# GpSimd weighs and sums the gathered expert rows between its own gathers: a Trainium2 kernel of four macaron layers

## The chip, the core and the metric

The kernel runs on one core of a Trainium2 chip. A core has five engines with queues of their own: TensorE (PE in the profile, its weight loads PEld), VectorE (DVE), ScalarE (ACT), GpSimd (POOL) and SyncE (SP), which here issues the plain DMAs. The metric is the device time of one launch in microseconds, the median of several runs; less is better.

## The reference

Four batches of 1024 tokens with 256 features go through four macaron layers: half a feed-forward part, attention, half a feed-forward part, each behind a layer norm and added to the input. Attention and feed-forward differ from layer to layer. What the change touches is the feed-forward of the last layer, a product-key mixture of experts:

```
h = (x @ W_in.T).reshape(B, T, H, HD)                        # H = 8 heads, HD = 32
top_a_s, top_a_i = top_k(einsum('bthd,hsd->bths', h, keys_a), K)     # K = 16 of 128
top_b_s, top_b_i = top_k(einsum('bthd,hsd->bths', h, keys_b), K)
...
top_scores, top_pos = top_k(prod_s_flat, K)                  # the best 16 of the sums
top_weights = softmax(top_scores)
sel_v = expert_v[top_expert_idx]                             # 16 rows of 32 floats per token and head
activation = sigmoid(einsum('bthd,d->bth', h, u_shared))[..., None]
weighted_v = einsum('bthk,bthkd->bthd', top_weights, sel_v)
merged = (activation * weighted_v).reshape(B, T, Dm)
out = layernorm(merged @ W_out.T) * ln_w + ln_b
```

It is run twice in each batch, before and after a fixed Gaussian attention: eight product-key layers in all, numbered 0 to 7.

## The kernel before, in words

A batch lies in SBUF as 8 tiles of 128 tokens. `program` writes the stages out one after the other for all engines; `end_stage` lets SyncE, ScalarE, VectorE and TensorE meet at the end of each stage, but not GpSimd, which runs on its own through the whole program. Every stage waits step by step: `stepper` makes VectorE wait for the semaphore of its own last instruction.

The order is: EARLY and LATE of batch 0 (nine stages: `coupling_ffn`, `attention` variant 0, `coupling_ffn`, `expert_ffn`, `attention` variant 1; then `expert_ffn`, `lora_ffn`, `attention` variant 2, `lora_ffn`). Then, for each batch b: `choose_experts` for all 8 tiles (layer 2b), `finish_experts` of layer 2b-1 and the store of batch b-1, the load and EARLY of batch b+1, `finish_experts` of layer 2b for six tiles, `gaussian_attention` for five tiles, `choose_experts` for five tiles (layer 2b+1), the last two tiles' finish, the rest of the Gaussian attention, `choose_experts` for three tiles, and LATE of batch b+1. The last batch has no next one, so no EARLY and LATE beside its gathers.

`choose_experts` (L1404) finds the 16 best experts of each token and head on VectorE: `choose(i)` for one tile, some 220 small instructions (L1513 to L1523 the searches for maxima and indices, L1528 to L1532 two table lookups of four tensor_tensor operations over 2048 elements and two sums), which end with the 128 indices of each token in `expert` (L1571) and the weights in `wt` (L1579). GpSimd's part (L1455) is a loop over groups n: a group is two heads of one tile, 32 gathers of 128 rows of 128 bytes by indirect DMA into one of five buffers `got` (L164 to L176). A tile has 4 groups, a layer 32, the program 256. The first gather of a tile waits for `indices_ready`; the first of a group waits until the group five back has been summed (`rows_used`).

`weigh` (L178) is VectorE's: it waits for the 32 gathers of a group, multiplies 128 x 1024 elements by the weights in place (L189) and sums 16 rows each with a tensor_reduce into `merged` (L192), which frees the buffer. Where in VectorE's program these pairs stand is set by a clock that runs while the program is written: `pass_time` adds estimated times of stages and of plan entries, and writes a weighing as soon as the group should have landed (`GROUP_US` 40.3, `LAND_US` 8.0). `finish_experts` (L1594) first writes all weighings still missing, then TensorE transposes `merged` (L1637) and projects.

Of the kernel before, what the change touches and what calls it, by code (L numbers as in the profile page):

```python
# [8 lines left out]
ALU = mybir.AluOpType  # L9
ACT = mybir.ActivationFunctionType  # L10
AX = mybir.AxisListType
# [44 lines left out]
FLIGHT = ("indices_ready", "gathered0", "gathered1", "gathered2", "gathered3", "gathered4", "rows_weighed", "rows_used",  # L56
          "stage_done", "stage_open", "loaded")
SLOTS = 5
# [4 lines left out]
GROUP_US = 40.3  # L63
LAND_US = 8.0
WEIGH_US = 3.2
PLAN_US = (318.0, 316.0, 465.0)


class Core:
# [6 lines left out]
    def __init__(self, nc, ctx, a):  # L76
# [8 lines left out]
        def sb(name, shape, dt=F32):  # L85
            return ctx.enter_context(nc.sbuf_tensor(name, shape, dt))
# [20 lines left out]
        self.merged = sb("merged", [P, T, D])  # L107
        self.vkeep = sb("vkeep", [P, D])

    def open(self, block):  # L110

        self.block, self.stages_done = block, 0
        self.loads = 0
        self.chosen = self.weighed = 0
        self.allowed = GPT * T
        self.landed = []
        self.clock = self.pool_free = 0.0
# [46 lines left out]
    def gather(self, pool, n):  # L164

        s, slot = self.sem, n % SLOTS
        i, part = n // GPT % RING, n % GPT
        if part == 0:
            pool.wait_ge(s["indices_ready"], n // GPT + 1)
        if n >= SLOTS:  # L170
            pool.wait_ge(s["rows_used"], n - SLOTS + 1)
        for j in range(RG):
            col = RG * part + j
            pool.indirect_dma_start(self.got[slot][:, j, :], None, self.a["L3_ffn_expert_v"],  # L174
                                    bass.IndirectOffsetOnAxis(self.expert[:, i, col:col + 1], 0))\
                .then_inc(s[f"gathered{slot}"], 16)  # L176

    def weigh(self, dve):  # L178

        n, s = self.weighed, self.sem  # L180
        self.weighed += 1
        self.clock = max(self.clock, self.landed[n]) + WEIGH_US
        i, t, part = n // GPT % RING, n // GPT % T, n % GPT
        rows = self.got[n % SLOTS][:, :, :]
        hs = slice(HG * part, HG * part + HG)
        dve.wait_ge(s[f"gathered{n % SLOTS}"], 16 * RG * (n // SLOTS + 1))
        if n:
            dve.wait_ge(s["rows_used"], n)
        dve.tensor_tensor(rows, rows, self.wt[:, i, hs, :].rearrange("p h k -> p (h k)").unsqueeze(2)  # L189
                          .broadcast_to([P, RG, HD]), ALU.mult).then_inc(s["rows_weighed"], 1)  # L190
        dve.wait_ge(s["rows_weighed"], self.weighed)
        dve.tensor_reduce(self.merged[:, t, HD * HG * part:HD * HG * (part + 1)].rearrange("p (h d) -> p h d", d=HD),  # L192
                          rows.rearrange("p (h k) d -> p h d k", k=KP), AX.X, ALU.add).then_inc(s["rows_used"], 1)

    def sent(self):

        for _ in range(GPT):
            self.pool_free = max(self.pool_free, self.clock) + GROUP_US
            self.landed.append(self.pool_free + LAND_US)

    def pass_time(self, dve, us):

        self.clock += us
        while self.weighed < min(len(self.landed), self.allowed) and self.clock >= self.landed[self.weighed]:
            self.weigh(dve)
# [754 lines left out]
def attention(k, variant):  # L960
# [12 lines left out]
    with ExitStack() as outer:  # L973
# [203 lines left out]
        with ExitStack() as ctx:  # L1177
# [144 lines left out]
            def _(dve):  # L1322
# [17 lines left out]
                for e in plan:  # L1340
                    k.pass_time(dve, PLAN_US[variant] / len(plan))
# [62 lines left out]
def choose_experts(k, x, tiles):  # L1404
# [3 lines left out]
    with ExitStack() as ctx:  # L1408
# [98 lines left out]
        def _(dve):  # L1507
# [26 lines left out]
            def choose(i):  # L1534
# [44 lines left out]
                link(dve.tensor_tensor(wt, wt, zt[:, 3, :].unsqueeze(2).broadcast_to([P, HP, KP]), ALU.mult))  # L1579
                dve.sem_inc(s["weights_ready"], 1)  # L1580

            k.clock += 25.0
            for i in range(N):
                while k.weighed < GPT * (tiles0 + i - RING + 1):
                    k.weigh(dve)
                choose(i)
                k.clock += 35.0
                k.sent()
                k.pass_time(dve, 4.0)
# [4 lines left out]
def finish_experts(k, layer, tiles):  # L1594

    nc, s, ps, a = k.nc, k.sem, k.ps, k.a
    with ExitStack() as ctx:
# [24 lines left out]
        def _(pe):  # L1622
# [11 lines left out]
            for t in tiles:  # L1634
                pe.wait_ge(s["rows_used"], GPT * (T * layer + t + 1))
                for c in range(C):
                    last = pe.transpose(ps[:, t % 4, c * P:(c + 1) * P],  # L1637
                                        k.merged[:, t, c * P:(c + 1) * P], k.ident[:, :])
# [21 lines left out]
        def _(dve):  # L1660
            link = stepper(dve, s["vector_step"])
            while k.weighed < GPT * (T * layer + q1):
                k.weigh(dve)
# [10 lines left out]
            for t in tiles:  # L1674
# [8 lines left out]
                                     op0=ALU.mult, op1=ALU.add)  # L1683
            k.allowed = GPT * (T * (layer + 1) + q1)
            k.pass_time(dve, 25.0)
# [4 lines left out]
def layout(inputs):  # L1690
# [13 lines left out]
    for n in ("L3_ffn_keys_a", "L3_ffn_keys_b"):  # L1704
# [4 lines left out]
EARLY = ((coupling_ffn, 85.0), (lambda k: attention(k, 0), 92.0), (coupling_ffn, 85.0), (expert_ffn, 93.0),  # L1709
         (lambda k: attention(k, 1), 138.0))  # L1710
LATE = ((expert_ffn, 93.0), (lora_ffn, 58.0), (lambda k: attention(k, 2), 88.0), (lora_ffn, 58.0))
# [3 lines left out]
def layers(k, stages):  # L1715

    for stage, us in stages:

        @k.block.vector
        def _(dve):  # L1720
            k.pass_time(dve, us)
        stage(k)
# [49 lines left out]
```

## Time and profile before

| | us |
|---|---|
| median of 3 runs | 19899.04 (19898.41 to 19927.82) |
| the profiled execution | 19906.94 |
| its span, first to last instruction | 19905.2 |
| GpSimd busy in the span | 8004.2 |
| VectorE busy | 8053.1 |
| TensorE busy | 6304.4 |
| ScalarE busy | 2374.0 |

No engine is busy for more than 40% of the span, so the time lies in waits. The views to read are GpSimd's line of gathers and what ended its idle time, the timelines of GpSimd and VectorE in the same stretch, and the busy times of single stages with and without gathers beside them.

### The profile page before, as it was taken

What the parts mean: (1) busy time and instruction counts of PE and PEld (TensorE: products, weight loads), DVE (VectorE), ACT (ScalarE), POOL (GpSimd) and SP (SyncE); (2) the same over time, 40 slices, a digit from 0 to 9 for tenths busy, and PEclk for the clock granted to TensorE, in tenths of its full rate; (3) what the DMA queues carried; (4) which work ended last, traced back from release to release, by engine and by line L of the source; (5) the groups of instructions that cost most, each with busy time, mean ns of one, the idle gap of its engine ahead of it and who ended that gap; (6) DMA issues with size and microseconds to landing.
All of it is one profiled execution on the core that took longest, in us unless ns stands there. A gap on an engine that the chain in (4) does not pass through costs nothing.

```text
span 19905.2 us, 84997 instructions
## 1 busy us (share of the span) xinstructions
PE 6304.4 (32%) x22424; PEld 2534.4 (13%) x22424; DVE 8053.1 (40%) x23864; ACT 2374.0 (12%) x2909; POOL 8004.2 (40%) x8225
## 2 busy tenths in 40 slices
PE   7666025450144303536024411444303440000100
PEld 2232011210020101112011110111102010000000
DVE  4457433254335452326434553224452556104300
ACT  2223001120011100113001200111200120000000
POOL 0000544404544335431444435442244432774577
PEclk6777555675555555567555555556655565555555
DMA  1210010020020002020002000102001100100000
GB/s 28 32 30 3 10 31 11 16 27 9 17 32 9 9 13 31 10 37 6 12 14 32 9 7 15 30 14 31 9 11 25 21 8 6 15 13 8 13 12 13
DMA packets 611342, 337.68 MB, mean 17 GB/s; under 512 B 348580, under 2 KB 560884, under 8 KB 610676
## 3 DMA queue, kind: packets, MB, share of 16 engines
q1 hardware_dynamic: 348712, 197.50, 5.9%
q0 software_dynamic: 262144, 134.74, 5.1%
q8 instruction: 178, 2.92, 0.1%
q14 instruction: 308, 2.52, 0.0%
HBM read 283.21 MB, written 48.43 MB: 17 GB/s over the span
## 4 chain that ended last, share of the span: by engine, by line
DVE 29%; issue 20%; PE 18%; another core or an unknown queue 18%; POOL 8%; DMA 3%; ACT 2%; SPq 1%; ACTq 0%; DVEq 0%; POOLq 0%
POOL got L174 8%; PE ps L1231 3%; PE ps L1266 3%; DVE a_part L1356 2%; DVE ps L1377 2%; DVE ps L1353 2%; PE ps L1251 2%; DVE p_topi L1523 2%; DVE p_topi L1519 1%; DVE p_hot L1528 1%; DVE p_hot L1531 1%; DVE p_first L1532 1%; DVE p_rest L1516 1%; DVE a_rd L1386 1%
## 5 line engine op out<-in xcount | busy, mean ns | idle before, releaser
L174 POOL DMA_INDIRECT got<-in_L_ffn_expert_v,expert x8192 | 7999.1, 976 | 11862.3 <-DVE merged L192 5128.8
L1231 PE MATMUL ps<-a_ka,a_qa 96*128 96x512 bf16 (+3 forms) x2816 | 1378.7, 516 | 2269.5 <-DVE a_part L1353 681.7
L1318 ACT ACTIVATE a_ex<-ps 128x1024 f32<-128x1024 f32 (+3 forms) x1408 | 1337.0, 965 | 4178.3 <-DVE ps L1377 1488.4
L1356 DVE TENSOR_REDUCE a_part<-ps 128x1 f32<-128x512 f32 (+3 forms) x1792 | 1061.4, 629 | 1108.6 <-remote 434.7
L1251 PE MATMUL ps<-a_qa,a_ka 99*128 99x512 bf16 (+3 forms) x2816 | 1111.2, 476 | 345.9 <-ACT a_ex L1318 178.5
L189 DVE TENSOR_TENSOR got<-got,wt 128x1024 f32<-128x1024 f32 x256 | 312.9, 1222 | 2045.8 <-DMA got<-in_L_ffn_expert_v,expert 2012.3
L1637 PE MATMUL ps<-ident,merged 128*128 128x128 f32 x128 | 34.3, 378 | 3445.4 <-DMA p_lnb<-in_L_ffn_ln_b 1648.7
L1266 PE MATMUL ps<-a_ex,a_va 128*32 128x512 f32 (+3 forms) x5632 | 978.4, 778 | 83.1 <-issue 58.1
L1353 DVE CUSTOM_DVE_ANT_0 ps<-ps,a_table 128x512 f32<-128x512 f32 x1024 | 695.9, 705 | 533.8 <-remote 379.7
L1475 PE MATMUL ps<-p_keys,p_hT 32*128 32x256 f32 x1024 | 115.5, 588 | 2478.0 <-ACT p_score L1495 2471.5
L1377 DVE SCALAR_TENSOR_TENSOR ps<-yT,a_al,ps 128x512 f32<-128x512 f32 x1024 | 714.1, 750 | 410.5 <-remote 292.5
L1231 PEld LDWEIGHTS ps<-a_ka,a_qa 96*128 96x128 bf16 x2816 | 285.8, 106 | 3622.1 <-issue 1343.2
L320 PE MATMUL ps<-ident,ln_y 128*128 128x128 f32 x584 | 139.3, 422 | 1796.9 <-issue 1081.3
L1504 ACT ACTIVATE wt<-wt 128x128 f32<-128x128 f32 x64 | 19.8, 309 | 4018.9 <-DVE wt L1558 4018.9
L192 DVE TENSOR_REDUCE merged<-got 128x64 f32<-128x1024 f32 x256 | 479.6, 1874 | 20.0 <-remote 11.4
L1637 PEld LDWEIGHTS ps<-ident,merged 128*128 128x128 f32 x128 | 21.0, 189 | 3460.6 <-DMA p_lnb<-in_L_ffn_ln_b 1651.0
L570 PE MATMUL ps<-e_w,e_h 128*128 128x256 f32 x1024 | 268.9, 419 | 580.7 <-ACT e_h L600 270.0
L1523 DVE FIND_INDEX8 p_topi<-p_top,p_rest 128x8 uint32<-128x128 f32 x1024 | 282.9, 288 | 406.6 <-issue 406.6
L1251 PEld LDWEIGHTS ps<-a_qa,a_ka 99*128 99x128 bf16 x2816 | 279.0, 112 | 968.7 <-ACT a_ex L1318 504.6
L1386 DVE RECIPROCAL a_rd<-ps 128x512 f32<-128x512 f32 x96 | 322.3, 3357 | 173.1 <-PE ps L1273 162.4
L1475 PEld LDWEIGHTS ps<-p_keys,p_hT 32*128 32x128 f32 x1024 | 68.3, 277 | 2496.0 <-ACT p_score L1495 2476.1
L416 DVE TENSOR_SCALAR cn_cs<-cn_th,cn_base 128x512 f32<-128x512 f32 x48 | 26.8, 558 | 854.1 <-ACT cn_th L498 771.1
(322 smaller groups left out, 10582.6 us busy)
## 6 DMA issues: line engine op xcount, KB each, us to landing
got<-in_L_ffn_expert_v,expert POOLq DMA_INDIRECT x8192
qk_parts<-a_parts SPq DMA_DIRECT2D x32, 768.0 KB
a_qa<-qk_parts SPq DMA_DIRECT2D x96, 256.0 KB
a_ka<-qk_parts SPq DMA_DIRECT2D x96, 256.0 KB
qk_parts<-a_parts SPq DMA_DIRECT2D x128, 96.0 KB
a_qa<-qk_parts SPq DMA_DIRECT2D x24, 512.0 KB
a_ka<-qk_parts SPq DMA_DIRECT2D x24, 512.0 KB
e_w<-in_L_ffn_W SPq DMA_DIRECT2D x64, 128.0 KB
```

The lines of the kernel that those rows point to most:

```text
L174: pool.indirect_dma_start(self.got[slot][:, j, :], None, self.a["L3_ffn_expert_v"], bass.IndirectOffsetOnAxis(self.expert[:, i, col:col + ...
L189: dve.tensor_tensor(rows, rows, self.wt[:, i, hs, :].rearrange("p h k -> p (h k)").unsqueeze(2) .broadcast_to([P, RG, HD]), ALU.mult).then ...
L192: dve.tensor_reduce(self.merged[:, t, HD * HG * part:HD * HG * (part + 1)].rearrange("p (h d) -> p h d", d=HD), rows.rearrange("p (h k) d ...
L1231: last = pe.matmul(bank[:, 0:width], qa[0:KT, h, qt * P:(qt + 1) * P], ka[0:KT, h, ch * HALF:ch * HALF + width], start=True, stop=True)
L1251: last = pe.matmul(bank[:, 0:width], ka[0:KT + 3, h, kt * P:(kt + 1) * P], qa[0:KT + 3, h, q0:q0 + width], start=True, stop=True)
L1266: last = pe.matmul(ps[PAD * hh:PAD * hh + PAD, 4 + half, q0 - half * HALF:q0 - half * HALF + width], va[:, kt, G * g + hh, :], ex[:, 2 * ( ...
L1318: act.activation(ex[:, 2 * (n // 2 % 2) + pair, :, 0:width], ps[:, 2 * (n % 2):2 * (n % 2) + 2, 0:width], ACT.Exp, scale=0.25).then_inc(s[ ...
L1353: dve.tensor_tensor_reduce(bank, bank, table[:, h % 2, u:u + HALF], 1.0, LOWEST, ALU.add, ALU.max, dst).then_inc(s["max_taken"], 1)
L1356: dve.tensor_reduce(dst, bank, AX.X, ALU.max).then_inc(s["max_taken"], 1)
L1377: last = dve.scalar_tensor_tensor(out=bank, in0=dist[:, u:u + HALF], scalar=al[:, 3, h:h + 1], in1=bank, op0=ALU.mult, op1=ALU.add)
L1386: link(dve.reciprocal(rd[:, :], ps[:, 4 + f % 2, :]))
L1523: last = dve.max_index(indices(i)[:, 8:16], values(i)[:, 8:16], rest_of(i))
```

## The change

GpSimd takes over the weighing. Beside the gathers of group n it issues, one by one, five operations on group n-1: the product with the weights after gather 5, three additions that halve the 16 rows to 8, 4 and 2 (after gathers 10, 14 and 18), and the last addition, into `merged`, after gather 22. After gathers 8, 16, 25, 28 and 31 it fills 480 bytes of each partition of a buffer that nobody reads, each fill behind the one before. The last group of each call of `choose_experts` is weighed right behind its last gather. `merged` has two copies, one for even and one for odd layers; GpSimd waits before it writes a copy until the layer two back was added (`layers_read`). The buffers `got` are three instead of five. VectorE's weighings and the clock that placed them are gone, and the order of the stages is as before.

```diff
-SLOTS = 5
+SLOTS = 3
-GROUP_US = 40.3
-LAND_US = 8.0
-WEIGH_US = 3.2
-PLAN_US = (318.0, 316.0, 465.0)
+STEPS = (5, 10, 14, 18, 22)
+REST = (8, 16, 25, 28, 31)
...
-        self.merged = sb("merged", [P, T, D])
+        self.merged = sb("merged", [P, 2, T, D])
+        self.rest = sb("rest", [P, 480], mybir.dt.uint8)
...
-    def gather(self, pool, n):
+    def gather(self, pool, n, behind):
...
                 .then_inc(s[f"gathered{slot}"], 16)
+            if behind and j in STEPS:
+                self.weigh(pool, n - 1, STEPS.index(j))
+            if j in REST:
+                if self.rests:
+                    pool.wait_ge(s["rested"], self.rests)
+                pool.memset(self.rest[:, :], 0).then_inc(s["rested"], 1)
+                self.rests += 1
+
+    def weigh(self, pool, n, step):
+
+        s, slot = self.sem, n % SLOTS
+        i, part = n // GPT, n % GPT
+        layer, t = i // T, i % T
+        rows = self.got[slot][:, :, :]
+        byhead = rows.rearrange("p (h k) d -> p h k d", k=KP)
+        if step == 0:
+            if part == 0:
+                pool.wait_ge(s["weights_done"], i + 1)
+            pool.wait_ge(s[f"gathered{slot}"], 16 * RG * (n // SLOTS + 1))
+            pool.tensor_tensor(rows, rows, self.wt[:, i % RING, HG * part:HG * part + HG, :].rearrange("p h k -> p (h k)")
+                               .unsqueeze(2).broadcast_to([P, RG, HD]), ALU.mult).then_inc(s["rows_summed"], 1)
+            self.sums += 1
+        elif step < 4:
+            k = KP >> step
+            pool.wait_ge(s["rows_summed"], self.sums)
+            pool.tensor_tensor(byhead[:, :, 0:k, :], byhead[:, :, 0:k, :], byhead[:, :, k:2 * k, :],
+                               ALU.add).then_inc(s["rows_summed"], 1)
+            self.sums += 1
+        else:
+            pool.wait_ge(s["rows_summed"], self.sums)
+            if t == 0 and part == 0 and layer >= 2:
+                pool.wait_ge(s["layers_read"], self.read_after[layer - 2])
+            d0 = HD * HG * part
+            pool.tensor_tensor(self.merged[:, layer % 2, t, d0:d0 + HD * HG].rearrange("p (h d) -> p h d", d=HD),
+                               byhead[:, :, 0, :], byhead[:, :, 1, :], ALU.add).then_inc(s["rows_used"], 1)
...
-            for n in range(GPT * tiles0, GPT * (tiles0 + N)):
-                k.gather(pool, n)
+            g0, g1 = GPT * tiles0, GPT * (tiles0 + N)
+            for n in range(g0, g1):
+                k.gather(pool, n, n > g0)
+            for step in range(len(STEPS)):
+                k.weigh(pool, g1 - 1, step)
...
-            while k.weighed < GPT * (T * layer + q1):
-                k.weigh(dve)
             dve.wait_ge(s["results_ready"], N)
```

On GpSimd the first call of `choose_experts` began like this before (`got` are the buffers, `indices_ready` and `rows_used` semaphores of VectorE):

```order
L1455 UNCONDITIONAL_BRANCH [waits barrier_Pool_Activation_PE_DVE_SP_gather]
L174 DMA got<-in_L_ffn_expert_v,expert 128x32 [waits indices_ready]
L174 DMA got<-in_L_ffn_expert_v,expert 128x32 x127
L174 DMA got<-in_L_ffn_expert_v,expert 128x32 [waits indices_ready]
L174 DMA got<-in_L_ffn_expert_v,expert 128x32 x31
L174 DMA got<-in_L_ffn_expert_v,expert 128x32 [waits rows_used]
L174 DMA got<-in_L_ffn_expert_v,expert 128x32 x31
```

and a group stands like this now (L193 the product, L199 the three halvings, L207 the last addition, L179 the fills):

```order
L193 TENSOR_TENSOR got<-got,wt 128x1024 [waits gathered1]
L171 DMA got<-in_L_ffn_expert_v,expert 128x32 x3
L179 MEMSET rest 128x480 [waits rested]
L171 DMA got<-in_L_ffn_expert_v,expert 128x32 x2
L199 TENSOR_TENSOR got<-got 128x2x256 [waits rows_summed]
L171 DMA got<-in_L_ffn_expert_v,expert 128x32 x4
L199 TENSOR_TENSOR got<-got 128x2x128 [waits rows_summed]
L171 DMA got<-in_L_ffn_expert_v,expert 128x32 x2
L179 MEMSET rest 128x480 [waits rested]
L171 DMA got<-in_L_ffn_expert_v,expert 128x32 x2
L199 TENSOR_TENSOR got<-got 128x2x64 [waits rows_summed]
L171 DMA got<-in_L_ffn_expert_v,expert 128x32 x4
```

The 32 gathers are the same; no more than six of them now stand in a row, and the waits for VectorE's sums have become waits for GpSimd's own steps.

On VectorE, at the end of a tile's choice and the beginning of a finish, two weighings stood before:

```order
L1579 TENSOR_TENSOR wt<-wt,p_z 128x128 [waits vector_step]
L189 TENSOR_TENSOR got<-got,wt 128x1024 [waits vector_step,rows_used,gathered4]
L192 TENSOR_REDUCE merged<-got 128x64 [waits rows_weighed]
L189 TENSOR_TENSOR got<-got,wt 128x1024 [waits rows_used,gathered0]
L192 TENSOR_REDUCE merged<-got 128x64 [waits rows_weighed]
L141 UNCONDITIONAL_BRANCH
L1659 UNCONDITIONAL_BRANCH [waits stage_open]
L1666 BN_STATS p_stats<-p_proj 128x6 [waits results_ready]
```

and now none:

```order
L1583 RECIPROCAL p_z<-p_z 128x8 [waits vector_step]
L1584 TENSOR_TENSOR wt<-wt,p_z 128x128 [waits vector_step]
L138 UNCONDITIONAL_BRANCH [waits weights_done]
L1660 UNCONDITIONAL_BRANCH [waits stage_open]
L1665 BN_STATS p_stats<-p_proj 128x6 [waits results_ready]
```

All 512 instructions of the weighings have left VectorE; the rest stands in the same order.

## Rows read from the trace of the kernel before

**Rows 1.** The profile's page, its first line.
```profile
span 19905.2 us, 84997 instructions
```
**Rows 2.** Gather line: min/median/max ns, first and last start; below, idle us and times.
```profile
L174 POOL DMA_INDIRECT got<-in_L_ffn_expert_v,expert x8192: 938/944/2491, 1986.3 to 19866.3; - x200
...
  DVE merged L192: 5128.8, 124
```
**Rows 3.** Groups by line: count, busy us, mean ns, idle us before and its releaser.
```profile
L189 DVE TENSOR_TENSOR got<-got,wt 128x1024 f32<-128x1024 f32 x256 | 312.9, 1222 | 2045.8 <-DMA got<-in_L_ffn_expert_v,expert 2012.3
...
L192 DVE TENSOR_REDUCE merged<-got 128x64 f32<-128x1024 f32 x256 | 479.6, 1874 | 20.0 <-remote 11.4
```
**Rows 4.** Timeline of GpSimd, last gathers of the first run: start, us, idle before.
```profile
2143.72 0.94 POOL L174 DMA_INDIRECT got<-in_L_ffn_expert_v,expert  x1 [0.30 <-issue]
2144.97 0.94 POOL L174 DMA_INDIRECT got<-in_L_ffn_expert_v,expert  x1 [0.30 <-issue]
```
**Rows 5.** Timeline of VectorE beside that run: start, us, idle before and its releaser.
```profile
1994.35 0.08 DVE L1516 MATCH_VALUE_LOAD p_rest<-p_top,p_score 128x8 f32 x1
1994.41 0.27 DVE L1516 MATCH_REPLACE8 p_rest<-p_top,p_score 128x128 f32<-128x128 f32 x1
1996.17 0.09 DVE L1519 MATCH_VALUE_LOAD p_topi<-p_top,p_score 128x8 f32 x1 [1.48 <-DVE p_rest L1516]
...
2071.86 0.09 DVE L1523 MATCH_VALUE_LOAD p_topi<-p_top,p_rest 128x8 f32 x1 [1.11 <-issue]
2073.26 0.29 DVE L1523 FIND_INDEX8 p_topi<-p_top,p_rest 128x8 uint32<-128x128 f32 x1 [1.31 <-issue]
...
2085.88 0.29 DVE L1540 CAST p_topf<-p_topi 128x256 f32<-128x256 uint32 x1 [9.53 <-remote]
...
2166.03 0.20 DVE L1523 FIND_INDEX8 p_besti<-p_best,p_crest 128x8 uint32<-128x50 f32 x1
```
**Rows 6.** Stretches: us, busy (instructions) of PE, PEld, DVE, ACT, POOL; clock, DMA.
```profile
14.00:1925.00 1911.00, 1325.80 (x4680) 517.01 (x4680) 1024.62 (x2128) 512.03 (x587) 0.00 (x0) 0.71 0.14 23
2688.00:4446.00 1758.00, 867.70 (x2928) 316.98 (x2928) 599.08 (x994) 297.27 (x362) 635.59 (x662) 0.63 0.15 22
5347.00:6693.00 1346.00, 587.66 (x1752) 221.47 (x1752) 558.35 (x1207) 211.44 (x222) 605.09 (x636) 0.59 0.12 19
141.00:512.00 371.00, 278.61 (x1108) 90.79 (x1108) 150.80 (x250) 78.53 (x97) 0.00 (x0) 0.60 0.14 19
2957.00:3581.00 624.00, 306.15 (x1110) 91.98 (x1108) 178.58 (x269) 78.43 (x97) 272.06 (x288) 0.53 0.12 17
1985.80:2182.10 196.30, 3.04 (x20) 2.15 (x20) 50.53 (x223) 2.25 (x3) 120.91 (x128) 0.50 0.08 11
7104.60:7149.70 45.10, 3.04 (x20) 2.15 (x20) 44.10 (x222) 2.25 (x3) 0.00 (x0) 0.50 0.00 0
17258.30:17616.70 358.40, 4.79 (x12) 2.99 (x12) 24.72 (x16) 1.53 (x4) 275.87 (x257) 0.50 0.09 12
4446.00:4508.00 62.00, 33.40 (x326) 27.13 (x326) 26.46 (x77) 17.31 (x38) 0.00 (x0) 0.74 0.10 29
```
**Rows 7.** Fills and selects of GpSimd by shape: count, busy us, mean ns, idle before.
```profile
L229 POOL MEMSET ones_b<- 128x512 bf16 x1 | 0.5, 525 | 0.3 <-POOLq L1764 0.3
L236 POOL MEMSET starts<- 128x1 f32 x16 | 0.6, 88 | 0.0
L237 POOL MEMSET ones<- 128x128 f32 x1 | 0.2, 194 | 0.0
L242 POOL TENSOR_SCALAR_AFFINE_SELECT ident<-ident 128x128 f32<-128x128 f32 x1 | 0.3, 292 | 0.2 <-POOL ident L241 0.2
```
**Rows 8.** A gather beside a weighing (timelines of both engines); the lookups' group by line.
```profile
17052.50 1.85 POOL L174 DMA_INDIRECT got<-in_L_ffn_expert_v,expert  x1 [0.30 <-issue]
...
17052.31 1.22 DVE L189 TENSOR_TENSOR got<-got,wt 128x1024 f32<-128x1024 f32 x1 [37.73 <-DMA got<-in_L_ffn_expert_v,expert]
...
L1531 DVE TENSOR_TENSOR p_hot<-p_hot,p_rise 128x2048 f32<-128x2048 f32 x128 | 293.3, 2292 | 4.4
```

More of the change, by code:

```diff
@@ L113, in open @@
         self.loads = 0
[L114 to L117, printed above, removed]
+        self.chosen = self.sums = self.finishes = self.rests = 0
+        self.read_after = {}
     def unique(self, name):
@@ L176, in gather @@
                 .then_inc(s[f"gathered{slot}"], 16)
[L178 to L205, printed above, removed]
+            if behind and j in STEPS:
[5 more added lines that the diff above has]
+                self.rests += 1
@@ L1578, in choose @@
                 link(dve.reciprocal(zt[:, 3, :], zt[:, 2, :]))
-                link(dve.tensor_tensor(wt, wt, zt[:, 3, :].unsqueeze(2).broadcast_to([P, HP, KP]), ALU.mult))
+                dve.tensor_tensor(wt, wt, zt[:, 3, :].unsqueeze(2).broadcast_to([P, HP, KP]),
+                                  ALU.mult).then_inc(s["weights_done"], 1)
+                dve.wait_ge(s["weights_done"], tiles0 + i + 1)
                 dve.sem_inc(s["weights_ready"], 1)
-            k.clock += 25.0
             for i in range(N):
-                while k.weighed < GPT * (tiles0 + i - RING + 1):
-                    k.weigh(dve)
                 choose(i)
-                k.clock += 35.0
-                k.sent()
-                k.pass_time(dve, 4.0)
     k.loads = k.loading(NL)
@@ L1637, in _ @@
                     last = pe.transpose(ps[:, t % 4, c * P:(c + 1) * P],
-                                        k.merged[:, t, c * P:(c + 1) * P], k.ident[:, :])
+                                        k.merged[:, layer % 2, t, c * P:(c + 1) * P], k.ident[:, :])
                 last.then_inc(s["transposed"], 1)
@@ L1682, in _ @@
             dve.scalar_tensor_tensor(out=xv, in0=pv.rearrange("p t n -> p (t n)"), scalar=0.5, in1=xv,
-                                     op0=ALU.mult, op1=ALU.add)
-            k.allowed = GPT * (T * (layer + 1) + q1)
-            k.pass_time(dve, 25.0)
+                                     op0=ALU.mult, op1=ALU.add).then_inc(s["layers_read"], 1)
+            k.finishes += 1
+            k.read_after[layer] = k.finishes
     k.loads = k.loading(3)
@@ L1706, in layout @@
     return r
-EARLY = ((coupling_ffn, 85.0), (lambda k: attention(k, 0), 92.0), (coupling_ffn, 85.0), (expert_ffn, 93.0),
-         (lambda k: attention(k, 1), 138.0))
-LATE = ((expert_ffn, 93.0), (lora_ffn, 58.0), (lambda k: attention(k, 2), 88.0), (lora_ffn, 58.0))
+EARLY = (coupling_ffn, lambda k: attention(k, 0), coupling_ffn, expert_ffn, lambda k: attention(k, 1))
+LATE = (expert_ffn, lora_ffn, lambda k: attention(k, 2), lora_ffn)
 AHEAD = 6
 def layers(k, stages):
[L1717 to L1721, printed above, removed]
+    for stage in stages:
         stage(k)
```

6 lines of the change are left out of this document (2 added, 4 removed).

## The prediction

> **What bounds the kernel now.** I began with the gather line. GpSimd issues 8192 gathers, the first at 1986.3 us and the last at 19866.3 us [rows 2]; behind that last one lie 38.9 us of the 19905.2 us span [rows 1, 2]. Its first 128 gathers run without a stop, the 128th starts at 2144.97: one every 1.249 us, 0.944 busy and 0.305 idle [rows 2, 4]. So a group of 32 takes 39.97 us and all 256 groups 10,230 us: half the span. The other half GpSimd waits, 5128.8 us of it for VectorE's sums of rows (L192) [rows 2], which free the five buffers. VectorE has the weighing at 1.222 + 1.874 = 3.10 us a group [rows 3], 793 us in all, but does it when the table of times in the program says so.
>
> The second thing to see is what gathers do to everybody else. One tile of `choose` takes VectorE 45.1 us where GpSimd is idle, and 196.3 us where 128 gathers run beside it, for the same 223 instructions [rows 6]. The timeline of VectorE shows how. The run of gathers begins at 1986.3; until 1994.4 the small instructions follow each other within 0.07 us; then one wait takes 1.48 us; soon they start exactly 1.40 us apart, and a wait for VectorE's own semaphore takes 9.5 us [rows 5]. The last of the 128 gathers ends at 2145.9 [rows 4], and only at 2166.0 are the instructions close together again [rows 5]. In the last phase, where GpSimd is never stopped, 256 gathers take 358.4 us: 1.400 us each, not 1.249 [rows 6]. I read the same number three times: **something serves a gather in 1.400 us**, and while it has a backlog every other engine gets one instruction through in 1.400 us. What it is no row shows. But the model fits the tail: each gather leaves 1.400 - 1.249 = 0.151 us behind, 128 of them 19.3 us, and 2145.9 + 19.3 = 2165.2. And it tells where the slowing begins: the wait at 1994.4 comes after 7 gathers, at a backlog of about 1.0 us.
>
> Then the stages. The nine stages of EARLY and LATE take 1911 us before the first gather, and 1758 + 1346 = 3104 us in the second batch beside 662 + 636 gathers [rows 6]. Those gathers are 41 groups, so weighings explain about 126 of these 1193 us; the rest is slowing. The first attention stage alone goes from 371 to 624 us [rows 6].
>
> **The change, part by part.** *A group on GpSimd.* It keeps 32 gathers, 39.97 us, and gains five tensor_tensor operations over 1024, 512, 256, 128 and 64 elements (1984 in all) and five fills of 480 elements. No row has a tensor_tensor of GpSimd. Fills cost 0.194 us for 128 elements and 0.525 for 512 [rows 7], in f32 and bf16, so 0.86 ns an element on 0.084 fixed: 0.50 us for 480, 2.5 for five. If bytes rather than elements counted, 0.19 and 0.9. An affine_select, which reads one stream and writes one, takes 0.292 for 128 [rows 7], 1.63 ns an element. Two inputs and one output I take as three such streams, 2.5 ns: 1984 x 2.5 ns + 5 x 0.084 = 5.4 us. Bounds: 1.63 ns (3.7 us), and 3.4, four streams (7.2 us). The hand-over between a gather and an operation I take at nothing, since 16 fills in a row stand without idle time between them [rows 7]; at worst each of the ten pays the gather's own 0.305, 3.0 us. So a group takes **39.97 + 5.4 + 2.5 = 47.9 us, bounds 44.6 and 52.7**.
>
> The Trainium skill, GPSIMD Engine Reference, section "Elementwise — side-by-side cycle accounting", measures 4497 ns for 2048 elements on GpSimd against 2293 on VectorE, and draws the rule to keep elementwise work on VectorE. The trace agrees on VectorE (2.292 us for 2048 [rows 8]). By that page, as an estimate, the five operations take about 4.4 us, a group 46.9, and the end comes 256 us earlier; by its rule the change loses a factor of two on the operations, which my sum contains.
>
> *The pace.* 47.9 is over 32 x 1.400 = 44.8, and the ten insertions are spread: at most six gathers stand between two of them, a backlog of 0.91 us, under the 1.0 at which VectorE was first held. So the backlog is cleared before it reaches the others. That is the main term: the other engines return to their undisturbed times. I take 0.9 of full speed for them beside gathers, not 1, because the first group of each of the 12 calls has only the fills (42.5 us, under 44.8), and because VectorE's and GpSimd's two-input operations get in each other's way.
>
> *VectorE's lookups against gathers.* A gather beside a weighing of 1.22 us took 1.85 instead of 0.94 [rows 8]; it ended 0.81 after the weighing did. `choose` has four operations of 2.29 us with two SBUF inputs a tile [rows 8]; today they mostly fall where GpSimd waits. Each will hold one gather, between 1.0 and 2.2 us, say 1.7: 6.8 us a tile, 435 us over 64 tiles; bounds 0 and 590. The Trainium skill, SBUF — State Buffer, "Who interferes with whom", says that a tensor_tensor with both inputs in SBUF contends with GpSimd's reads, and infers that descriptor generation is spared; by that the 435 us would be nothing. The trace differs at the weighing, 1.85 against 0.94 us.
>
> *VectorE's weighings* go: 793 us, part beside waits, part in the stages that bound. GpSimd no longer waits for L192; with `merged` doubled it may run two layers ahead, so the only stops left are for new indices.
>
> *The sum.* GpSimd needs 64 x 47.9 + 16 x 6.8 = 3174 us a batch. The others, undisturbed: 1911 [rows 6] + 16 x 45.1 = 722 + three starts of `choose` at 16 (1986.3 - 1925 - 45.1) = 48 + 62 for the first finish and Gaussian part [rows 6] + about 100 (estimate, scaled from these 62) for the remaining finishes, Gaussian part, load and store = 2843; at 0.9, 3159. GpSimd bounds, narrowly, and is seldom without indices; 150 us for those stops. So the end is 1986.3 + 256 x 47.9 (12,262) + 435 + 150 + about 42 for the tail (38.9, and the five operations in a row instead of two on VectorE) = 14,875, say **14,900 us**. The profiled execution took 19,906.9 with a span of 19,905.2, the median is 19,899.0, so it is a quarter less by either.
>
> **Rivals.** (1) *The pace helps only in part*: events of the others add to the backlog, and they run at 0.6 of full speed. A batch then is GpSimd's 3174 plus what is left of the others' work, 2843 - 0.6 x 3174 = 939, so 4113; 1925 + 3 x 4113 + a last batch of 3174: 17,440. For it: 0.91 against 1.0 is a thin margin. Against: the tail at 2166 fits with nothing added for some 200 VectorE instructions.
>
> (2) *GpSimd's operations are dearer*: two-input work at twice my price, plus a start-up at each change between gather and operation. At 56 us a group: 1986 + 14,336 + 435 + 42 = 16,800. It eats the whole gain only from 68 us a group, 20 more than I take. For it: no such row exists; against: fills and affine_selects run at plain prices.
>
> (3) *Slower: the group stays under 44.8 us, or breaks don't clear the backlog.* Since GpSimd now never pauses for weighings, the others are held all the time, at the 45.1/196.3 = 0.23 of the tile beside 128 gathers. A batch is 3174 + 2843 - 730 = 5287: 1925 + 15,861 + 3174 = 20,960. The point that decides is 0.34 of full speed, where the same sum gives 19,910. It happens if operations and fills add less than 4.84 us, as with the low prices of both (3.7 + 0.9 = 4.6), so it is the lower bound of my own terms.
>
> (4) *Lookups don't hold gathers* (the rule of the SBUF page, worked out from my rows): 435 less, 14,440.
>
> **How the numbers follow.** Forecast with its own spread, 14,300 to 15,700: 0.60. (1), 15,700 to 18,400: 0.17. (2): 0.10. (3): 0.08. (4): 0.03. No change within 0.2% (40 us, about what a measurement of this kernel can tell from none): 0.02. The range 14,300 to 17,600 leaves out (3), the upper ends of (1) and (2) and the low bound of the group. Faster 0.90, same 0.02, slower 0.08.
>
> **What would show it.** Right: 32 gathers with ten insertions in 47 to 49 us throughout; no VectorE instructions 1.40 us apart in `choose`, tiles near 50 us beside gathers; attention of the second batch near 400 us instead of 624; GpSimd's idle time by cause nearly all "issue". Wrong: starts 1.40 us apart, tiles over 100 us, or GpSimd groups over 53 us.

## The result and the profile after

The changed kernel took 14957.81 us (median, 14922.29 to 14980.26) against 19910.16 before on the same chips: ratio 0.7509, 95% interval 0.75 to 0.7518. The prediction was 14,900 in 14,300 to 17,600. The profiled execution took 14932.09 with a span of 14930.3. The profile of experiment 5 below is of an execution of 17963.27 us, 1.8% over the median of its runs, so stage times read from it may be too long by up to these 321 us in all.

The groups by line on GpSimd (count | busy, mean ns | idle before, and what ended it):

```profile
L171 POOL DMA_INDIRECT got<-in_L_ffn_expert_v,expert x8192 | 8112.8, 990 | 4788.4 <-DVE expert L1576 2648.0 <-issue 2137.7 <-DMA got<-in_L_ffn_expert_v,expert 0.3
L199 POOL TENSOR_TENSOR got<-got 128x512 f32<-128x512 f32 (+2 forms) x768 | 663.3, 864 | 16.1
L179 POOL MEMSET rest<- 128x480 uint8 x1280 | 662.7, 518 | 0.5
L193 POOL TENSOR_TENSOR got<-got,wt 128x1024 f32<-128x1024 f32 x256 | 493.5, 1928 | 57.0 <-DMA got<-in_L_ffn_expert_v,expert 52.4 <-issue 1.0
L207 POOL TENSOR_TENSOR merged<-got 128x64 f32<-128x64 f32 x256 | 104.7, 409 | 5.2
```

Where the gathers waited 5128.8 us for sums [rows 2], no such wait is left. What is left is "issue", the pause between one gather and the next, and 2648.0 us for new indices. The waits of GpSimd (total, times, longest) say how that splits:

```profile
POOL got L171 <- DVE expert L1576: 2648.0, 4, 1953.0
```

1953.0 is the start of the program; the other three stops share 695.0 us.

A stretch of GpSimd's timeline, across one insertion of each kind (start, duration, and in brackets the idle time before):

```profile
2780.40 0.94 POOL L171 DMA_INDIRECT got<-in_L_ffn_expert_v,expert  x1 [0.30 <-issue]
2781.34 0.52 POOL L179 MEMSET rest<- 128x480 uint8 x1
2782.02 0.95 POOL L171 DMA_INDIRECT got<-in_L_ffn_expert_v,expert  x1 [0.17 <-issue]
...
2788.27 0.94 POOL L171 DMA_INDIRECT got<-in_L_ffn_expert_v,expert  x1 [0.30 <-issue]
2789.24 1.92 POOL L193 TENSOR_TENSOR got<-got,wt 128x1024 f32<-128x1024 f32 x1
2791.31 0.98 POOL L171 DMA_INDIRECT got<-in_L_ffn_expert_v,expert  x1 [0.16 <-issue]
```

An insertion starts at most 0.03 us after its gather, and the next gather 0.16 to 0.17 after the insertion, where two gathers lie 0.30 apart. So each insertion costs its group its duration less about 0.13 us. A group away from `choose` takes 46.02 us, one beside its lookups 50 to 52 (median of all 256: 46.3).

Busy times by stretch (PE, PEld, DVE, ACT, POOL, the granted clock, DMA share, GB/s): the nine stages without gathers, EARLY and LATE of the second batch; then the first attention without gathers, the first tile of `choose`, the same attention in the second batch, its first 50 us, and a later tile of `choose`:

```profile
14.30:1897.90 1883.60, 1289.80 (x4680) 509.65 (x4680) 1024.18 (x2128) 511.85 (x587) 0.00 (x0) 0.73 0.15 23
2359.80:3630.30 1270.50, 838.50 (x2912) 307.68 (x2912) 543.20 (x927) 297.10 (x359) 924.29 (x1013) 0.69 0.23 32
4233.70:5150.40 916.70, 551.70 (x1742) 209.59 (x1741) 500.04 (x1146) 210.83 (x221) 744.92 (x822) 0.65 0.18 27
...
140.60:498.20 357.60, 262.12 (x1108) 89.20 (x1108) 150.87 (x250) 78.49 (x97) 0.00 (x0) 0.65 0.15 20
1958.40:2062.90 104.50, 3.03 (x20) 2.15 (x20) 49.83 (x224) 2.26 (x3) 84.77 (x87) 0.50 0.08 11
2486.20:2924.70 438.50, 298.44 (x1108) 92.08 (x1108) 151.54 (x251) 78.63 (x97) 358.30 (x401) 0.57 0.20 27
2486.20:2536.20 50.00, 0.00 (x0) 0.00 (x0) 0.67 (x1) 0.00 (x0) 40.80 (x47) 0.52 1.05 141
...
5225.00:5271.90 46.90, 3.04 (x20) 2.15 (x20) 44.72 (x222) 2.25 (x3) 39.30 (x38) 0.50 0.08 11
```

The nine stages take 1270.5 + 916.7 = 2187.2 us beside gathers, 3104 before [rows 6], and 1883.6 without any: 0.86 of full speed. VectorE's and TensorE's work in the attention is the same as without gathers (151 us; 1108 matmuls); what grew is the time between, and TensorE's busy time, by 36 us, at a granted clock of 0.57 instead of 0.65 (means between its levels of 1.2 and 2.4 GHz, 0.5 and 1). A tile of `choose` is back at 46.9 us; the first one of a call that GpSimd starts along with it is not (104.5): the first group of a call has fills and no operations, 41.9 us. Starts of VectorE 1.37 to 1.43 us after the one before fell from 854 to 123 in the whole program (counted in the two traces).

### The profile page after: what moved, and what is told of

It reads as the page before. It is cut to its first block, busy times and chain, and to the rows that moved or that the text cites. A ratio compares the mean times of both kernels' runs of the same rounds, so it can differ in the third digit from the quotient of the medians.

```text
span 14930.3 us, 86861 instructions
## 1 busy us (share of the span) xinstructions
PE 6107.4 (41%) x22424; PEld 2483.7 (17%) x22424; DVE 7361.1 (49%) x23352; ACT 2377.0 (16%) x2909; POOL 10037.3 (67%) x10785
## 3 DMA queue, kind: packets, MB, share of 16 engines
q0 software_dynamic: 262144, 134.74, 6.9%
## 4 chain that ended last, share of the span: by engine, by line
POOL 25%; PE 22%; DVE 22%; issue 21%; another core or an unknown queue 3%; DMA 3%; ACT 1%; SPq 1%; ACTq 0%; DVEq 0%; POOLq 0%
POOL got L171 20%; PE ps L1234 4%; PE ps L1269 3%; PE ps L1254 3%; DVE a_part L1358 3%; DVE ps L1355 2%; DVE ps L1379 2%; POOL got L199 2%; POOL rest L179 2%; DVE a_rd L1388 2%; PE ps L561 1%; PE ps L448 1%; POOL got L193 1%; PE ps L573 1%
## 5 line engine op out<-in xcount | busy, mean ns | idle before, releaser
L171 POOL DMA_INDIRECT got<-in_L_ffn_expert_v,expert x8192 | 8112.8, 990 | 4788.4 <-DVE expert L1576 2648.0
L199 POOL TENSOR_TENSOR got<-got 128x512 f32<-128x512 f32 (+2 forms) x768 | 663.3, 864 | 16.1
L179 POOL MEMSET rest<- 128x480 uint8 x1280 | 662.7, 518 | 0.5
L193 POOL TENSOR_TENSOR got<-got,wt 128x1024 f32<-128x1024 f32 x256 | 493.5, 1928 | 57.0 <-DMA got<-in_L_ffn_expert_v,expert 52.4
```

The lines of the kernel that those rows point to most:

```text
L179: pool.memset(self.rest[:, :], 0).then_inc(s["rested"], 1)
L193: pool.tensor_tensor(rows, rows, self.wt[:, i % RING, HG * part:HG * part + HG, :].rearrange("p h k -> p (h k)") .unsqueeze(2).broadcast_t ...
L199: pool.tensor_tensor(byhead[:, :, 0:k, :], byhead[:, :, 0:k, :], byhead[:, :, k:2 * k, :], ALU.add).then_inc(s["rows_summed"], 1)
```

## The experiments

My theory, **pace**: a gather occupies something for 1.400 us; as long as gathers come slower than that and well spread, no backlog stands and the other engines run free. The rival, **waits for sums**: the gain is that GpSimd no longer waits for VectorE's weighings. Ratios are to the kernel before on the same chip.

**1. No fills.**

```diff
-REST = (8, 16, 25, 28, 31)
+REST = ()
```

> The change without its five fills a group. By the trace of the change a fill takes 0.52 us and costs its group about 0.40, so a group falls from 46.0 to 44.0 us, under the 44.8 (32 x 1.400) that the pace asks for. Pace theory (the gain is that gathers come slower than one in 1.400 us): the backlog grows by 0.8 us a group and is past 1.0 us after two groups, VectorE's instructions stand 1.40 us apart again, a choose tile beside gathers takes over 100 us instead of some 50, and the time is 16,000 to 20,400 us. Rival (the gain is that GpSimd no longer waits for VectorE's sums of rows): nothing depends on the fills, 2 us less in each of 256 groups that partly lie beside other work, 14,450 to 14,950 us.

19064.86 us, ratio 0.9508 (0.9492 to 0.9524); a group takes 44.2 us. The first tile, and the second batch's first attention, by stretch:

```profile
1986.90:2183.10 196.20, 3.04 (x20) 2.15 (x20) 51.57 (x222) 2.25 (x3) 135.64 (x143) 0.50 0.07 11
2689.30:3680.30 991.00, 299.16 (x1108) 91.30 (x1108) 153.66 (x251) 78.61 (x97) 617.55 (x653) 0.53 0.10 15
```

Leaving out 663 us of work that computes nothing costs 20 points of the ratio, some 4,000 us. The attention takes 991.0 us with the same busy times of PE and DVE. The waits for sums cannot be most of the gain.

**2. The same insertions in a bunch.**

```diff
-            if behind and j in STEPS:
-                self.weigh(pool, n - 1, STEPS.index(j))
-            if j in REST:
...
+        if behind:
+            for step in range(len(STEPS)):
+                self.weigh(pool, n - 1, step)
+        for _ in REST:
...
```

> The same 32 gathers, five operations and five fills a group as in the change, but all ten insertions behind the last gather of the group, so that 32 gathers stand in a row: the group's mean pace is the same 46 to 47 us, only the spread is gone. Pace theory with a backlog: 32 x 0.151 = 4.8 us of backlog before the break; others are held from the seventh gather on, some two thirds of the time, at 0.23 of full speed in it, so about 0.45 on the whole: 16,500 to 19,000 us. If only the mean pace counts, or if only the waits for sums counted: within 2% of the change, 14,800 to 15,300 us.

17779.37 us, ratio 0.8876 (0.8856 to 0.8896). A group takes 47.6 us, more than the change's 46.0, and still the attention takes 793 us. The mean pace is not enough; the spread counts.

**3. Pace alone, in the kernel before.**

```diff
-GROUP_US = 40.3
+GROUP_US = 46.3
+REST = (1, 3, 5, 7, 9, 11, 13, 15, 17, 20, 22, 24, 26, 28, 31)
...
+            if j in REST:
+                if self.rests:
+                    pool.wait_ge(s["rested"], self.rests)
+                pool.memset(self.rest[:, :], 0).then_inc(s["rested"], 1)
+                self.rests += 1
```

> The kernel before, VectorE still weighing in its order by the table of times and merged in one copy; only 15 fills of 480 bytes are put between the gathers of each group (15 x 0.40 = 6.0, so 46.0 us a group), and the table of times is told 46.3 us for a group. Pace alone. Pace theory: choose's tiles beside gathers fall from 196 to about 50 us, the first attention of the second batch from 624 to about 440, the nine stages from 3104 to about 2350 us a batch; GpSimd's waits for the sums stay. 16,000 to 17,500 us. Rival (the waits for sums are the gain): no gain, 6 us more in each of 256 groups partly beside other work, 19,900 to 21,400 us.

15375.54 us, ratio 0.7681 (0.7645 to 0.7717): 23.2 of the 24.9 points of the change, by fills and a table of times that knows of them, with VectorE still weighing, and 625 us better than the best I expected. The stretches of the first tile and the same attention, and GpSimd's waits:

```profile
1968.00:2013.50 45.50, 3.03 (x20) 2.15 (x20) 44.47 (x223) 2.25 (x3) 38.74 (x42) 0.50 0.06 10
2516.10:3016.20 500.10, 305.90 (x1108) 91.84 (x1108) 173.39 (x265) 78.71 (x97) 417.01 (x512) 0.55 0.18 26
```
```profile
POOL got L176 <- DVE expert L1578: 2417.6, 3, 1962.1
...
POOL got L176 <- DVE merged L199: 751.5, 29, 90.6
```

The first tile, whose gathers have all 15 fills from the start, takes 45.5 us beside them, for 196.3 [rows 6]. And the waits for sums fall from 5128.8 to 751.5 us although VectorE still does the weighing: they too came mostly from held engines, as far as the new times in the table have no part in it, which was not tried apart.

**4. One copy of `merged` in the change.**

```diff
-        self.merged = sb("merged", [P, 2, T, D])
+        self.merged = sb("merged", [P, T, D])
...
-            if t == 0 and part == 0 and layer >= 2:
-                pool.wait_ge(s["layers_read"], self.read_after[layer - 2])
+            if part == 0 and layer and (t == 0 or t == 6 and layer % 2):
+                pool.wait_ge(s["layers_read"], layer + (layer + 1) // 2 - (t == 0 and layer % 2))
...
```

> The change with one copy of merged: the last addition of a layer's first group waits until the finish of the layer before has been read. Worked out on the trace of the change: the odd layers lose nothing (the first six tiles of the layer before are finished before their indices are chosen), the even layers hold GpSimd from some 60 us after their start until the finish of the odd layer, about 300 us, of which some 225 to 260 lie in the stop that GpSimd has anyway before the next odd layer. Pace theory: 15,050 to 15,600 us. If the second copy of merged were a main part of the gain: over 16,500 us.

16015.97 us, ratio 0.7993 (0.798 to 0.8006): 4.8 points less than the change, some 960 us, more than I expected. GpSimd's waits:

```profile
POOL got L171 <- DVE expert L1576: 2883.0, 7, 1981.8
...
POOL merged L207 <- DVE x L1681: 652.9, 2, 327.1
POOL merged L207 <- DVE xp L1681: 325.8, 1, 325.8
```

The three stops of 327 us are where I put them. But I had them covered in part by the stops for indices, and those came to 2883.0 - 1981.8 = 901 us instead of 695: two of the three before odd layers shrank, to 135 and 144 us, but the first grew to 356, and three new ones of 72 to 98 us stand before the even layers. Together GpSimd stands 1185 us longer. How the loss comes about is not settled. TensorE waits for `merged` only in the last batch, and yet the three batches before take 3510, 3565 and 3590 us, each counted from the start of its `choose` to that of the next, instead of 3254, 3284 and 3308. And the first attention, ahead of any wait that the edit adds, already took 514 us instead of 438.5. So the 4.8 points are not shown to be the price of the waits alone.

**5. Fills of half the size.**

```diff
-        self.rest = sb("rest", [P, 480], mybir.dt.uint8)
+        self.rest = sb("rest", [P, 240], mybir.dt.uint8)
```

> The change with fills of 240 bytes instead of 480: each takes about 0.30 us by the two sizes seen, and costs its group 0.18 instead of 0.40, so a group falls from 46.0 to about 45.0 us, just over the 44.8 of the pace; but the breaks between gathers are shorter, and 15 gathers with small breaks lie between the operation after the 23rd gather and the one after the sixth of the next group: 15 x 0.151 less about 0.7 makes a backlog of up to 1.9 us where the change has 1.2. Pace theory with a backlog that counts from about 1.0 us: the others are held for about a fifth of the time, 15,100 to 15,700 us, slower than the change although GpSimd has 256 us less to do. If only the mean pace counted: the change less up to 165 us, 14,750 to 14,950.

17642.49 us, ratio 0.8808 (0.8794 to 0.8823): far outside both. A group takes 45.0 us, over the 44.8, and yet more than half of the change's gain is gone. This broke my reading of 44.8 as the deciding point, and I formed another: **the held state is a backlog that something else begins, and a group clears only what it has over 44.8 us**: 0.2 us at 45.0, 1.2 at 46.0. What seems to begin it shows in the change's own profile: for its first 50 us an attention only loads, at a DMA share of 1.05 (the stretch above), and a weighing in such a stretch had to wait for rows that were late:

```profile
4441.60 1.91 POOL L193 TENSOR_TENSOR got<-got,wt 128x1024 f32<-128x1024 f32 x1 [4.83 <-DMA got<-in_L_ffn_expert_v,expert]
```

All eight such waits of 4.6 to 5.3 us in the change end 55 to 99 us behind the first instruction of an attention stage (the one shown, 56 us; the stretch above runs from 47 to 97 us behind its own). And the stage just ahead of the second batch's first attention, a `coupling_ffn`, still took 96 us in experiment 5, for 88 in the change and 168 in the kernel before: in that stage the engines were nearly free.

**6. Three long breaks after those loads**, in the first layer of experiment 5 alone.

```diff
-            if j in REST:
+            for _ in range(40 if j == 31 and n in (16, 17, 18) else j in REST):
```

> The kernel with fills of 240 bytes (45.0 us a group, 17,642 us), with three long breaks in the first layer alone: behind the groups 16, 17 and 18 of 256, just after the loads at the start of the second batch's first attention, 40 fills in place of the last, some 12.7 us each. If the held state is a backlog that these loads begin and that a group of 45.0 us clears by only 0.2 us: the three breaks clear up to 38 us of it, attention runs free from then on and its stage falls from 979 to 500 to 650 us, while the same stage of the third batch, which has no breaks, stays near 950; the whole time falls by some 350 to 450 us, to 17,150 to 17,350. If the slowing is a matter of the momentary pace alone, or of something that each gather does to its neighbours: the stage gets shorter only by the breaks themselves, some 40 us, to 900 to 950.

17075.37 us, one run (before: 19914.44): a ratio of 0.857 for the 0.881 of experiment 5, some 470 us less, and 75 us below the range I gave. The attention with the breaks, and 180 us of it after the last break; then the same two stretches of experiment 5:

```profile
2602.00:3124.50 522.50, 288.64 (x1108) 90.64 (x1108) 153.77 (x250) 78.71 (x97) 425.16 (x563) 0.58 0.18 24
...
2926.00:3106.00 180.00, 97.05 (x402) 34.09 (x395) 37.85 (x49) 32.92 (x40) 146.45 (x167) 0.60 0.09 12
```
```profile
2603.60:3583.10 979.50, 313.91 (x1108) 91.83 (x1108) 156.74 (x250) 78.54 (x97) 701.15 (x804) 0.52 0.13 18
...
2926.00:3106.00 180.00, 37.53 (x136) 10.31 (x136) 16.60 (x27) 8.44 (x12) 146.58 (x168) 0.50 0.09 12
```

979.5 became 522.5 us; the breaks themselves lengthen their three groups by 42 us (58.9 to 59.3 instead of 45.0). In the 180 us after them GpSimd is as busy as without them (146.5 us, 128 gathers in both), and TensorE does 402 matmuls instead of 136. So the momentary pace does not hold the engines; what was left behind does. The third batch's attention, without breaks of its own, took 780 us; I expected 950, against 943 in experiment 5. Why it gained too is open.

**7. and 8. Ten fills a group, in all layers or in the even ones.**

```diff
-REST = (8, 16, 25, 28, 31)
+REST = (1, 3, 6, 8, 12, 16, 20, 25, 28, 31)
```

> The change with ten fills of 480 bytes a group instead of five, 48.0 us a group instead of 46.0, the backlog never over 0.4 us. If the pace is settled at 46.0 and GpSimd bounds half of each batch (the odd layers, where it has no stop) and the others the other half: 32 x 2.0 us more in each of three odd layers, nothing in the even ones, both layers in the last batch: 64 x 5 = 320 us more, 15,150 to 15,350 us, with the stops for indices shorter by 64 us each. If GpSimd bounded everywhere: 512 more, 15,450. If more pace still speeds up the others (attention of the second batch under 438 us): under 15,150.

> The change with ten fills a group in the even layers alone, where GpSimd stops some 240 us for indices, and five in the odd layers. If the others bound that half of a batch and the pace is settled: the stops shrink by 64 us each and the time is that of the change up to the last batch, where GpSimd has no stop, 64 us more: 14,930 to 15,050 us. If the slower gathers also let attention run faster (438 us towards the 358 without gathers): 14,750 to 14,930, a kernel faster than both.

Ten everywhere: 14913.43 us, ratio 0.745 (0.7437 to 0.7462), no slower than the change with some 660 us more fills. Ten in the even layers: 15098.03, ratio 0.7547 (0.7526 to 0.7567), outside both expectations: attention ran at 411 us instead of 438, but LATE, beside the odd layers, took 1011 instead of 921; that is not explained. With ten everywhere GpSimd's stops for indices are 2106.0 - 1973.9 = 132 us instead of 695 (waits of GpSimd):

```profile
POOL got L171 <- DVE expert L1576: 2106.0, 2, 1973.9
```

So at 48.0 us a group GpSimd bounds nearly everywhere, at 46.0 the others still bound in the first three batches, and the best lies between.

**9. Eight fills.**

```diff
-REST = (8, 16, 25, 28, 31)
+REST = (2, 8, 12, 16, 20, 25, 28, 31)
```

> The change with eight fills of 480 bytes a group, the three new ones where most gathers stand in a row: 47.2 us a group. With ten (48.0) GpSimd had one stop for indices in the whole run, so it bounds there, and PE waited some 2800 us for merged; 0.8 us less in 256 groups is 205 us, if the others stay as free as with ten: 14,650 to 14,780 us, faster than the change and than ten fills. If clearing the backlog by 2.4 us a group instead of 3.2 holds the others as at 46.0: 14,850 to 14,960.

14732.48 us, ratio 0.7399 (0.7389 to 0.741): faster than both kernels, 1.5% below the change. EARLY and LATE of the second batch, by stretch:

```profile
2370.50:3594.40 1223.90, 821.22 (x2912) 303.08 (x2912) 536.74 (x927) 296.96 (x359) 970.36 (x1093) 0.70 0.24 33
4152.00:4991.90 839.90, 539.02 (x1736) 207.71 (x1736) 501.54 (x1150) 209.99 (x220) 693.58 (x787) 0.66 0.18 28
```

2063.8 us instead of 2187.2, with 47.2 us a group.

**10. VectorE weighs, paced as in experiment 3, with two copies of `merged` and three buffers.**

```diff
-SLOTS = 5
+SLOTS = 3
...
-        self.merged = sb("merged", [P, T, D])
+        self.merged = sb("merged", [P, 2, T, D])
...
```

> The kernel before with the 15 fills of 480 bytes (VectorE weighs), and with merged in two copies, for whose space two of the five buffers go. Set beside the same kernel with one copy (15,375 us) it gives the second copy's worth where VectorE weighs, and set beside the change the worth of moving the weighing itself. If the second copy is worth as much here as in the change (some 5% of the time of before): 14,400 to 14,900 us, and the weighing on GpSimd gains nothing by itself. If VectorE's 793 us of weighings and the waits for them cost the others time: 15,000 to 15,500 us. If three buffers are too few for VectorE's order: over 15,500.

15529.91 us, ratio 0.7755 (0.7742 to 0.7767), 1% slower than experiment 3 and just in the range that I had given to too few buffers. The second copy and the two missing buffers were not tried apart, so what moving the weighing is worth by itself stays open; between this and the change lie 2.5 points.

**11. and 12. What the 1.400 us goes with**, in the kernel before: rows of half the length, and rows for 64 partitions only.

```diff
-            pool.indirect_dma_start(self.got[slot][:, j, :], None, self.a["L3_ffn_expert_v"],
+            pool.indirect_dma_start(self.got[slot][:, j, :HD // 2], None, self.a["L3_ffn_expert_v"].rearrange("n (a d) -> (n a) d", a=2),
...
```
```diff
-            pool.indirect_dma_start(self.got[slot][:, j, :], None, self.a["L3_ffn_expert_v"],
-                                    bass.IndirectOffsetOnAxis(self.expert[:, i, col:col + 1], 0))\
+            pool.indirect_dma_start(self.got[slot][:P // 2, j, :], None, self.a["L3_ffn_expert_v"],
+                                    bass.IndirectOffsetOnAxis(self.expert[:P // 2, i, col:col + 1], 0))\
...
```

> The kernel before with each gather fetching 64 bytes a row instead of 128 (from other places of the table; half of every gathered row is left at zero): as many rows, half the bytes. The last 256 gathers, which nothing stops, took 358.4 us before, 1.400 each. If the 1.400 us goes with the bytes: 0.70, so the gathers go out at GpSimd's own 1.249 us, 320 us for 256, no backlog, a choose tile beside them near 50 us, and the whole kernel 15,300 to 16,500 us. If it goes with the number of rows, or with the instruction: 1.400 again, a tile at 196 us, 19,800 to 20,100 us.

> The kernel before with each gather fetching rows for 64 partitions instead of 128 (the other half is left at zero): half the rows and half the bytes, as many instructions. If the 1.400 us goes with rows or bytes: about 0.70 us a gather, and no backlog if GpSimd's own 1.249 us does not halve as well; if that halves too, to about 0.62 to 0.75, the balance decides. A choose tile beside gathers then falls from 196 towards 50 us. If it goes with the instruction: 1.400 for each of the last 256 gathers again, and 196 us a tile.

A stretch of 256 gathers near the end, where nothing stops GpSimd, and the gathers' DMA queue (packets, MB, share), for half rows:

```profile
19457.10:19815.50 358.40, 4.79 (x12) 3.00 (x12) 24.73 (x16) 1.54 (x4) 273.50 (x257) 0.50 0.08 6
```
```profile
q0 software_dynamic: 262144, 67.63, 4.6%
```

and for half the partitions:

```profile
19831.20:20189.60 358.40, 4.79 (x12) 2.99 (x12) 24.73 (x16) 1.53 (x4) 272.71 (x256) 0.50 0.05 6
```
```profile
q0 software_dynamic: 262144, 67.63, 2.8%
```

358.4 us for 256 gathers both times, 1.400 each as before [rows 6], with half the bytes and, in the second, half the rows. So the time goes with neither the bytes nor the rows. What stays the same is the instruction and its 32 packets (262144 / 8192), which no run tells apart. The whole: 19899.52 and 20274.44 us in one run each (before: 19914.44). The second is slower with half the data. That fits the backlog: its gathers leave GpSimd every 1.209 us instead of 1.249, so each leaves 0.19 us behind instead of 0.15.

## Why the prediction was right, and where its steps missed

**The bound and the main term were right**: the 1.400 us and the pace carry the gain (experiments 1 to 3). The sum came within 0.4%, but by two misses that cancel, in part by luck. Against 14,875:

- *The group*, 47.9 predicted, 46.0 measured: 256 x 1.88 = 481 us too much. The operations take 1261.5 us / 256 = 4.93 us a group (5.4 taken), the fills 2.59 (2.5). The hand-over, taken at nothing, is a gain of 0.13 us for each of ten. The Trainium skill, GPSIMD Engine Reference, section "Elementwise — side-by-side cycle accounting", has the figure from which I estimated 4.4 us for the operations; the trace has 1.928 us for 1024 elements, less per element than the page's 4497 ns for 2048, and more in sum because of four short operations.
- *Stops for indices*, 150 predicted, 695 measured: 545 us too little. This is the step that failed. I let GpSimd bound, with 3174 us a batch against the others' 3159. In the first three batches the others bound. From the start of one `choose` of all 8 tiles to the next they took 3254, 3284 and 3308 us, at 0.86 of full speed and not 0.9; GpSimd needed about 64 x 46.02 + 464 / 4 = 3061 and stood 255, 218 and 222 us before the odd layer. TensorE's waits for `merged` lie in the last batch, which has no EARLY and LATE beside its gathers; there GpSimd bounds (TensorE's waits in the whole run, then from 12207 to 13060 us and from 13680 to the end):

```profile
PE ps L1638 <- POOL merged L207: 2031.7, 13, 211.4
...
PE ps L1638 <- POOL merged L207: 821.5, 5, 181.7
...
PE ps L1638 <- POOL merged L207: 1205.7, 7, 211.4
```

  So the two misses hang together in part: while the others bound, what a cheaper group saves comes back as a longer stop. That they cancel as closely as they do is luck.
- *Lookups and ends of calls*: 435 predicted, for the lookups alone; 12,940 us from first to last gather less 695 and 256 x 46.02 leaves 464. Of these the longer gathers are about 8112.8 - 8192 x 0.944 = 380, and the waits for late rows 52. Rival 4 falls. A lookup on VectorE and the gather beside it (timelines of both engines):

```profile
2104.16 2.29 DVE L1533 TENSOR_TENSOR p_hot<-p_first,number 128x2048 f32<-128x2048 f32 x1
...
2104.32 2.94 POOL L171 DMA_INDIRECT got<-in_L_ffn_expert_v,expert  x1 [0.31 <-issue]
```

  The Trainium skill, SBUF — State Buffer, "Who interferes with whom", infers that such a tensor_tensor spares the generation of descriptors. That does not carry over to this gather: 2.94 instead of 0.94 us.
- *The start* came 27 us earlier (1959.0; the first attention, without any gather, took 357.6 us at a granted clock of 0.65 instead of 371 at 0.60), *the tail* took 31 us instead of 42.

-481 + 545 + 29 - 27 - 11 = 55, and 14,875 + 55 is the span.

**The deciding point of rival 3 was wrong.** I had it at 44.8 us a group. Without fills, at 44.2, the engines were held as it says, but the time was 19,065, still 4.9% under the kernel before and not over it as 20,960 is. And at 45.0 the time was 17,642. And six gathers in a row were not the whole of the spread: from the operation after gather 22 to the next group's first one 15 gathers go out with only three fills between, which by my own arithmetic (15 x 0.151 less 3 x 0.38) leaves 1.1 us, over the 1.0 at which VectorE was first held. The change at 46.0 was nearer to the edge than the "thin margin" of rival 1 says: at 45.0 over half the gain is gone (11.9 of 24.9 points are left).

**What would show it**: the groups came in at 46, not 47 to 49; tiles near 50, but 104 to 116 for the first one where GpSimd starts with it (layers 0, 1, 3 and 5), which was among my signs of being wrong; attention at 438.5, not 400.

## What to carry to other kernels

When every engine slows down beside one engine's transfers, count those transfers a microsecond before counting bytes: here the kernel lost a quarter of its time because gathers were issued every 1.249 us where one is served in 1.400. Filling the issuing engine's time with useful work, spread evenly, is worth more than the work itself, and a margin over the bare balance is needed to clear what other loads leave behind (45.0 us a group: 17,642; 46.0: 14,958; 47.2: 14,732; 48.0: 14,913). And when different engines bound different stretches, sum each stretch by itself: here the others bound three batches and GpSimd the last.

## What the hardware showed that I had not expected

- What lags behind is not the moving of the rows. In the kernel before, VectorE was held until 2166 us [rows 5], yet from 2148 on GpSimd was idle and the DMA engines moved nothing (stretch of the kernel before; the last two figures are the DMA's):

```profile
2148.00:2166.00 18.00, 0.00 (x0) 0.00 (x0) 2.98 (x23) 0.00 (x0) 0.00 (x0) 0.50 0.00 0
```

  The packets of a gather start 0.70 us after its end on GpSimd, for the 128th of that run as for the first.
- The 1.400 us of a gather is independent of its bytes and its rows. Each gather moves 134.74 MB / 8192 = 16,448 bytes, 64 more than its rows; with half the data 67.63 / 8192 = 8,256, again 64 more. In all cases it is 32 packets, 16 with the rows and 16 of 4 bytes. So a fixed part of each gather stays, and the time with it; that this part is what takes the time is not shown. The Trainium skill, DMA: Bandwidth & Descriptors, "Why a DMA increments its semaphore by 16 and not by 1", says that a DMA issued by GpSimd posts 16 increments whatever its shape; the 16 packets of 4 bytes agree with it in number. Of the 131,072 increments of all gathers the trace of the kernel before has records of 23,999, that of the change of 77,750. So it may be the increments that queue up, or their recording; no run here tells whether either holds the other engines.
- The held state outlives its cause: 42 us of breaks made one stage 457 us shorter, and the whole run by some 470.
- A GpSimd operation between two gathers hides 0.13 us of the gathers' own pause.
